# Graph gate with a quarter of its edge columns left unsorted, a pipelined ball norm, and attention vectors folded into the projection

### Which function is being tuned?

```python
xn = _layernorm(x, axis=-1)
# ball norm: h = logmap0(proj(xn)), a row factor from the length of each row of xn
# first graph attention
xt = jnp.matmul(xn, weight).reshape(-1, heads, out_ch)
alpha_l = jnp.einsum('ehd,hd->eh', xt[row], attn_l)
alpha_r = jnp.einsum('ehd,hd->eh', xt[col], attn_r)
...
# gate: 131072 edges, 4 heads x 4 experts
h = (x_flat @ W_gat).reshape(M, HEADS, NUM_EXPERTS)
a_src = (h * att_src).sum(-1)
a_dst = (h * att_dst).sum(-1)
e = leaky_relu(a_src[src] + a_dst[dst], negative_slope=0.2)
e_max = segment_max(e, dst)
ee = exp(e - e_max[dst])
denom = segment_sum(ee, dst)
agg = segment_sum(h[src] * (ee / denom[dst])[:, :, None], dst)
```

### Which lines change?

Of the 1024 columns of edges only 768 (`S1`) are given places and sent; the sorted list shrinks from 132 to 100 groups. The other 256 (`SU`) are taken as they come by a new loop of 32 groups between the two blocks of the gate. There a step's destinations can lie anywhere: the selection has the 128 lanes twice and 25 tiles of four heads (100 columns) instead of one window's 24, and every message matmul goes over all 1152 sum columns (512, 512 and 128) instead of 128. The selection pattern over the columns is made by eight compares of 1152 instead of one operation on 8 x 128. Sends by block are now 64 (ball norm), 32 (first attention), 64, 512, 32 and 64 (gate). The ball norm's loop is unrolled with two buffers, so that neighbouring groups overlap, and its PSUM is doubled. In the first attention the attention vectors are multiplied into eight more columns of the projection weight, and ScalarE takes the rows out of PSUM, instead of products and reductions on VectorE for every group.

```diff
-SG = 132
+TH = 25
+SU = 256
+S1 = S0 - SU
+SG = 100
...
-    chunks = S0 // CHUNK
+    chunks = S1 // CHUNK
...
-                    send(nc, pool, places, 96)
+                send(nc, pool, places, 64)
...
+                measure(0)
+                measure(1)
+                normalise(0)
+                for i in range(NG):
+                    if i + 1 < NG:
+                        normalise(i + 1)
+                    ratio(i)
+                    if i + 2 < NG:
+                        measure(i + 2)
+                    shrink(i)
...
+                root(0)
+                root(1)
+                lengths(0)
+                for i in range(NG):
+                    logarithm(i)
+                    evacuate(i, 0)
+                    if i + 1 < NG:
+                        lengths(i + 1)
+                    if i + 2 < NG:
+                        root(i + 2)
+                    evacuate(i, 1)
...
-                send(nc, pool, places, 64)
+                send(nc, pool, places, 32)
...
+                    for c in range(KD):
+                        last = nc.tensor.matmul(pr[:, n % 8, 0:D + 2 * H0], k.XT[:, c, n * P:(n + 1) * P], w[:, c, :], start=c == 0, stop=c == KD - 1)
...
+                    last = nc.scalar.activation(row[:, i % 2, t, :], pr[:, n % 8, 0:R0], ACT.Copy)
...
-                    send(nc, pool, places, S0 - places.done)
+                    send(nc, pool, places, S1 - places.done)
...
+            UG = SU // U0
...
+                    def turn_rows(g):
+                        landed.wait(dve, g)
+                        selected.wait(dve, after(g, -1), 1)
+                        for k2 in range(2):
+                            nc.vector.tensor_scalar(rpick[:, k2], row[:, g[1] % 2], lane[:, k2:k2 + 1], None, ALU.is_equal).then_inc(turned.sem, 1)
...
+                        for u in range(U0):
+                            last = nc.vector.tensor_scalar(pick[:, g[1] % 2, u, :], along[:], steps(ulo, g, 1, u), None, ALU.is_equal)
...
+                    def select(g):
+                        turned.wait(pe, g, 2)
+                        sel_used.wait(pe, after(g, -1), 1)
+                        for u in range(U0):
+                            for k2 in range(2):
+                                for r in range(3):
+                                    last = nc.tensor.matmul(psel[:, u // 4, u % 4 * TH * GH:(u % 4 + 1) * TH * GH], rpick[:, k2, u * P:(u + 1) * P],
+                                                            uT3[:, r, k2, :], start=k2 == 0 and r == 0, stop=k2 == 1 and r == 2)
+                        last.then_inc(selected.sem, 1)
+
+                    def scatter(g):
+                        picked.wait(pe, g, 1)
+                        widened.wait(pe, g, 1)
+                        for u in range(U0):
+                            for r in range(3):
+                                for c0, c1 in ((0, 512), (512, 1024), (1024, RL)):
+                                    last = nc.tensor.matmul(sums[0:RW, c0:c1], wide[:, g[1] % 2, r, u, :], pick[:, g[1] % 2, u, c0:c1],
+                                                            start=False, stop=False, skip_group_check=True)
+                        last.then_inc(scattered.sem, 1)
+
+                    def body(g):
+                        select(after(g, 1))
+                        scatter(g)
```

More of the change, by code:

```diff
@@ L252, in places_phase @@
         s = Scope(nc, es, "pl")
[L253 to L262, removed]
+        si = s.sb("si", [P, S1], I32)
+        di = s.sb("di", [P, S1], I32)
+        ti = s.sb("ti", [P, 2, S1], I32)
+        w = s.sb("w", [P, S1])
+        hi = s.sb("hi", [P, S1])
+        member = s.sb("member", [P, NW, S1 + 1])
+        run = s.sb("run", [P, 2, S1 + 1])
+        one = s.sb("one", [P, S1 + 1])
+        place = s.sb("place", [P, S1])
+        moves = s.sb("moves", [P, S1, 4])
         windows = s.sb("windows", [1, SG + 2, 4], I32)
-        junk = s.sb("junk", [P, S0])
+        junk = s.sb("junk", [P, S1])
         empty = s.sb("empty", [P, SG, 3])
@@ L360, in _, with ball_norm_phase @@
                 nc.vector.tensor_copy(windows[:], off[:]).then_inc(placed, 1)
-def layernorm_phase(nc, k, name, src, keep=None, scale=None, shift=None, ball=None, places=None):
+def ball_norm_phase(nc, k, ball, places):
     with ExitStack() as es:
-        s = Scope(nc, es, name)
+        s = Scope(nc, es, "ln0")
         stats = s.sb("stats", [P, GT, 6])
[L370 to L389, removed]
@@ new lines, in ball_norm_phase @@
+        mv = s.sb("mv", [P, 2, GT, 2])
+        sd = s.sb("sd", [P, 2, GT])
+        rows = s.sb("rows", [P, 2, GT, D])
+        inner = s.sb("inner", [P, 2, GT, D])
+        pt = s.ps("pt", [P, 2, KD, 1024])
+        sq = s.sb("sq", [P, D])
+        n2 = s.sb("n2", [P, 2, GT])
+        nrm = s.sb("nrm", [P, 2, GT])
+        z = s.sb("z", [P, 2, 8, GT])
+        stats_ready, sd_ready, rows_ready, squared, norms, ratios, logs, inner_ready, order, aorder = (s.sem(n) for n in (
+            "stats_ready", "sd_ready", "rows_ready", "squared", "norms", "ratios", "logs", "inner_ready", "order", "aorder"))
@@ L391, in layernorm_phase, with _, measure @@
+        turned, evacuated = [s.sem(f"turned{j}") for j in range(2)], [s.sem(f"evacuated{j}") for j in range(2)]
         with nc.Block() as block:
+            @block.gpsimd
+            def _(pool):
+                send(nc, pool, places, 64)
             @block.vector
             def _(dve):
-                stats_ready.open(dve)
-                rows_ready.open(dve)
                 chain = Chain(dve, order)
[L397 to L400, removed]
+                def measure(i):
+                    b = i % 2
+                    if i > 0:
+                        dve.wait_ge(stats_ready, i)
@@ L415, in _ @@
[L415 to L440, removed]
@@ new lines, in ratio @@
+                def ratio(i):
+                    c, c2, top, r = (z[:, i % 2, j, :] for j in range(4))
+                    dve.wait_ge(norms, i + 1)
+                    chain(nc.vector.tensor_scalar_min(c, nrm[:, i % 2], MAXNORM))
+                    chain(nc.vector.tensor_scalar(r, c, -1.0, 1.0, ALU.mult, ALU.add))
+                    chain(nc.vector.reciprocal(r, r))
+                    chain(nc.vector.scalar_tensor_tensor(top, c, 1.0, r, ALU.add, ALU.mult))
+                    nc.vector.tensor_tensor(c2, c, c, ALU.mult).then_inc(ratios, 1)
+                    dve.wait_ge(ratios, i + 1)
@@ new lines, in shrink @@
+                def shrink(i):
+                    c, c2, top, r, ser, m = (z[:, i % 2, j, :] for j in range(6))
+                    chain(nc.vector.tensor_scalar_max(r, nrm[:, i % 2], MIN_NORM))
+                    chain(nc.vector.reciprocal(r, r))
+                    chain(nc.vector.tensor_scalar(ser, c2, 1.0 / 7, 1.0 / 5, ALU.mult, ALU.add))
+                    chain(nc.vector.tensor_tensor(ser, ser, c2, ALU.mult))
+                    chain(nc.vector.scalar_tensor_tensor(ser, ser, 1.0 / 3, c2, ALU.add, ALU.mult))
+                    chain(nc.vector.tensor_scalar(m, c, 0.05, None, ALU.is_lt))
+                    dve.wait_ge(logs, i + 1)
+                    chain(nc.vector.scalar_tensor_tensor(top, z[:, i % 2, 6, :], 0.5, r, ALU.mult, ALU.mult))
+                    chain(nc.vector.scalar_tensor_tensor(ser, ser, 1.0, top, ALU.add, ALU.subtract))
+                    chain(nc.vector.tensor_tensor(ser, ser, m, ALU.mult))
+                    chain(nc.vector.tensor_tensor(top, ser, top, ALU.add))
+                    dve.wait_ge(rows_ready, i + 1)
+                    if i >= 2:
+                        dve.wait_ge(turned[1], KD * (i - 1))
+                    for t in range(GT):
+                        last = nc.vector.tensor_scalar(inner[:, i % 2, t, :], rows[:, i % 2, t, :], top[:, t:t + 1], None, ALU.mult)
+                    last.then_inc(inner_ready, 1)
@@ L448, in _ @@
                 chain = Chain(act, aorder)
[L449 to L470, removed]
@@ new lines, in root, with lengths @@
+                def root(i):
+                    act.wait_ge(stats_ready, i + 1)
+                    if i >= 2:
+                        act.wait_ge(rows_ready, i - 1)
+                    nc.scalar.activation(sd[:, i % 2], mv[:, i % 2, :, 1], ACT.Sqrt, bias=k.eps[:, 0:1]).then_inc(sd_ready, 1)
+                def lengths(i):
+                    act.wait_ge(rows_ready, i + 1)
+                    if i >= 2:
+                        act.wait_ge(inner_ready, i - 1)
+                    for t in range(GT):
+                        last = nc.scalar.activation(sq[:], rows[:, i % 2, t, :], ACT.Square, accum_out=n2[:, i % 2, t:t + 1])
+                        if t + 1 < GT:
+                            chain(last)
+                    last.then_inc(squared, 1)
+                    act.wait_ge(squared, i + 1)
+                    nc.scalar.activation(nrm[:, i % 2], n2[:, i % 2], ACT.Sqrt).then_inc(norms, 1)
@@ L472, in _ @@
+                root(1)
```

(255 more changed lines are left out.)

153 lines of the change are left out of this document (97 added, 56 removed).

### Where does the old version spend its time?

The page is one execution under the profiler, slowest core; times in us unless marked ns, Lnnn a source line. Parts: engine busy times, 40 slices in busy tenths (PEclk is TensorE's granted clock), DMA queues, the critical chain, the costliest instruction groups (busy, mean ns, idle before and its releaser), DMA issues. The chain is left out here.

```text
span 9234.8 us, 146190 instructions
## 1 busy us (share of the span) xinstructions
PE 6596.3 (71%) x38037; PEld 4441.2 (48%) x38038; DVE 5932.0 (64%) x10124; ACT 2645.8 (29%) x5520; POOL 4202.9 (46%) x4080
## 2 busy tenths in 40 slices
PE   1278842288886317688667888888888888788595
PEld 1234422277775312266444555555555555455363
DVE  5536641166666668877647888888888888623133
ACT  3004421155553101044312333333333333222121
POOL 4747777677777700000105555555555555200202
PEclk8689975599997559999888999999999999899897
DMA  1200000122222150000035555555555555400222
GB/s 51 59 11 3 3 2 6 43 55 55 55 54 46 31 152 0 0 1 0 12 137 160 168 167 165 166 168 168 165 166 167 167 167 167 114 38 5 105 73 83
DMA packets 583931, 774.49 MB, mean 84 GB/s; under 512 B 205924, under 2 KB 436822, under 8 KB 582094
## 3 DMA queue, kind: packets, MB, share of 16 engines
q0 software_dynamic: 212672, 480.18, 20.1%
q1 hardware_dynamic: 371152, 293.07, 10.8%
HBM read 674.07 MB, written 99.92 MB: 84 GB/s over the span
## 5 line engine op out<-in xcount | busy, mean ns | idle before, releaser
L2643 POOL DMA_INDIRECT kept_XT<-ktable,edge_coli x1248 | 1299.1, 1041 | 1051.3 <-PE edge_pacc L2767 706.7
L1325 POOL DMA_INDIRECT gate_gs<-gate_stable,gate_idx x1056 | 1119.4, 1060 | 356.9 <-issue 336.7
L239 POOL DMA_INDIRECT gate_slots<-places_chunk x1024 | 1052.3, 1028 | 346.3 <-issue 310.4
L2734 PE MATMUL edge_pq<-kept_X,edge_MT 128*128 x3312 | 962.3, 424 | 62.3 <-issue 33.7
L2844 ACT ACTIVATE sums_acc<-edge_pacc x1632 | 638.4, 391 | 1138.4 <-PE edge_pacc L2767 1119.4
L2767 PE MATMUL edge_pacc<-kept_XT,edge_M 128*128 128x264 f32 x2448 | 924.2, 465 | 0.0
L2734 PEld LDWEIGHTS edge_pq<-kept_X,edge_MT 128*128 128x128 f32 x3312 | 508.7, 191 | 481.1 <-issue 473.2
L2766 PE MATMUL edge_pacc<-edge_zb 128*128 128x264 bf16 x1632 | 489.3, 300 | 195.1 <-DVE kept_XT L2963 180.0
L2643 POOL DMA_INDIRECT edge_rest<-ktable,edge_coli x416 | 442.7, 1064 | 314.0 <-PE edge_pacc L2767 198.5
L2900 DVE TENSOR_TENSOR kept_XT<-kept_XT,edge_pep 128x1024 f32<-128x1024 f32 x312 | 381.1, 1222 | 191.4 <-PE edge_pep L2714 172.1
L2907 DVE TENSOR_TENSOR kept_XT<-kept_XT,edge_pq 128x512 f32<-128x512 f32 x622 | 413.0, 685 | 136.9 <-PE edge_pq L2734 118.6
(11 more groups left out here) (608 smaller groups left out, 13250.5 us busy)
## 6 DMA issues: line engine op xcount, KB each, us to landing
edge_attr<-in_edge_attr SPq DMA_DIRECT2D x1664, 32.0 KB
gate_row<-gate_rows SPq DMA_DIRECT2D x134, 256.0 KB
early_experts<-gate_y SPq DMA_DIRECT2D x98, 256.0 KB, 2.2
combine_y<-early_experts SPq DMA_DIRECT2D x28, 896.0 KB, 9.4
edge_mask<-step_mask SPq DMA_DIRECT2D x824, 28.2 KB
kept_XT<-ktable,edge_coli POOLq DMA_INDIRECT x1248
gate_gs<-gate_stable,gate_idx POOLq DMA_INDIRECT x1056
gate_slots<-places_chunk POOLq DMA_INDIRECT x1024, 2.1
```

The source lines that it names most:

```text
L239: nc.gpsimd.indirect_dma_start(places.slots, bass.IndirectOffsetOnAxis(ap=places.chunk[:, c % 3, u, 3:4].bitcast(I32), axis=0), places.chu ...
L1325: nc.gpsimd.indirect_dma_start(gs[:, g[1] % 2, u, :], None, stable, bass.IndirectOffsetOnAxis(ap=idx[:, g[1] % 2, u:u + 1], axis=0)).then_ ...
L2643: nc.gpsimd.indirect_dma_start(kv(g, h)[:, n % HG, H1:], None, ktable, bass.IndirectOffsetOnAxis(ap=coli[:, g[1] % 2, n:n + 1], axis=0)).t ...
L2734: last = nc.tensor.matmul(pq[:, m, j % 2 * D:(j % 2 + 1) * D], MT[:, q % 2, j, :], qf[:, bass.ds(r[0], D)], start=True, stop=True)
```

### How fast was the old version?

| what | value |
| --- | --- |
| time, median of 3 runs | 9245.0 us (9241.77 to 9257.21) |
| the profiled execution | 9236.45 us, span 9234.8 us |
| granted TensorE clock, mean | 0.882 |
| busy: PE / DVE / POOL / ACT | 71% / 64% / 46% / 29% |
| ball norm | 98 to 244 us |
| projection of the first attention | 244 to about 335 us |
| second mixer stage | 645 to about 1345 us |
| first block of the gate | 1419 to about 1765 us |
| second block of the gate | about 1765 to 3260 us |

### What happened to the run time?

Run time went down by 2.4%.

The kernel after takes 9024.2 us (median of 4 runs, 9008.3 to 9030.4) against 9243.4 us before (4 runs): a ratio of 0.976, 95% interval 0.9748 to 0.9772. The profiled execution has a span of 9020.9 us, 213.9 us less than before, at a mean granted clock of 0.909.

A forecast was written before the change was run, and what follows sets the result against it. GpSimd was taken to bound the kernel around the change, with TensorE binding the new loop. The terms -240 - 350 + 537 - 45 - 13 - 11 sum to -122 us, hence 9120 us, range 9050 to 9190.

The forecast's parts named there:

- the price of a matmul: New loop on TensorE: 512 columns about 0.25 us at full clock, 128 columns 0.078; 24 sets make 13.9 us a group.
- the term for the new loop: Between the gate's blocks: 32 groups at 16 us plus 25 for filling and draining, about 537 us added.
- Filling and draining: New loop of the gate: 25 us on top of its 32 groups.
- the projection: First attention: the changed projection saves about 11 us.
- the ball norm: VectorE and ScalarE, busy 73 of 146 us each in turn, overlap: about 100 us, so 45 saved.
- That TensorE would bind, and at which clock: New loop: TensorE binds at about 16 us a group, with the clock near 0.98.
- The way to slower: New loop keeps half clock (0.57): about 32 us a group, loop 1050, kernel about 9635 us; chance of slower 0.07.
- VectorE's busy time: New loop: 7.0 us a group plus the compares and the wider selection, about 14 us.
- The sends of the gate's first block: Gate's first block: 192 fewer sends save about 243 us, less a few for new tables: about 240.
- the 32 groups taken out: Gate's second block: 32 groups without experts, 11.0 us each and bound by GpSimd's gathers, removed: about 350 us saved.
- the placing: Placing of the edge columns, on 768 columns: saves about 13 us.

### Why was the prediction wrong?

The change made the kernel faster as forecast, by 219 us where 122 were forecast, and the time of 9024 us lies below the range of 9050 to 9190.

**The main cause of the outcome.** A send takes about 1.3 us of GpSimd's queue: 206 instructions, nearly all of them sends, filled 261 us of the gate's first block before, while the other engines had next to nothing to do. The change takes 256 of the 1024 sends away. In the gate's first block, which waited for the last of them, that is 247 us (353 before, 106 after). In exchange 32 of 132 groups of gathers, 11.0 us each and bound by GpSimd, become 32 groups of 13.8 us bound by TensorE, plus filling and draining: 352 us less in the old loop and 466 more in the new. Together that is 247 + 352 - 466 = 133 us. With the old norm and projection put back, the kernel was also 133 us faster than before; that includes 14 us from the placing of fewer columns, and in its profiled execution the unchanged stages behind the gate were 26 us longer. The ball norm and the projection bring the other 85 us, but only because 64 sends have left their stages: without the gate's part, with all the sends in place, they brought 11.

**The new loop: the step that failed.** The step is the price of a matmul in the term for the new loop. The prediction priced a set of three message matmuls (512, 512 and 128 columns) at 0.25 + 0.25 + 0.078 = 0.578 us, added 2 to 3.7 us for the 48 small matmuls that select a group's destination logits, and had TensorE at about 16 us a group and the loop at 537 us. Measured were 0.495 us a set, 2.28 us of selections, 13.8 us a group and 466 us. Filling and draining, forecast at 25 us, took 466 - 32 x 13.83, or 24. This term alone is 70 of the 97 us that the forecast missed by; the projection adds 19 and the ball norm 8.

Both prices were read from the wrong kind of row. The 0.25 was half of a third of this block, in the timeline of the kernel before, at a granted clock of 0.50:

```profile
1790.92 1.51 PE L1469 MATMUL gate_sums<-gate_zero 128*120 128x512 bf16 x3 [20.49 <-DMA gate_b<-in_L_ffn_b]
```

The 1.51 us hold the whole of the last matmul, which is drawn 0.64 us long. The starts are (1.51 - 0.64)/2, or 0.44 us apart, and half of that is 0.22 us; in the new loop 512 columns cost (0.495 - 0.057)/2, or 0.22 us. The 0.078 was a mean over the whole second block, over groups at a granted clock of 0.98 and groups at 0.57, and over bursts of 24 that each hold their last matmul in the same way. With the messages of the new loop cut into nine pieces of 128 columns the piece cost 0.057 us and the kernel took 9026 us, against 9024 without the cuts, so it was the reading of the rows, not an overhead of short matmuls, that made the price too high.

The Trainium skill has two figures for this, on its page "TensorE: Matmul & The Clock Gate", section "Back-to-back issue gap": N/2.4 + 2.5 ns at the full clock, about 56 ns for 128 columns, for an isolated matmul, and a sustained 81 ns for 128 columns in a stream where each has its weight load. In the loop with nine pieces every matmul has its weight load, and the trace agrees with the first figure (57 ns), not with the second; here the measurement decides.

**That TensorE would bind, and at which clock: right.** TensorE was busy for 390 of 390 us, at a granted clock of 1.00, and VectorE waited 35 us there for TensorE's selections. The way to slower, a loop that stays near half clock, did not happen: the first block of messages took 13.94 us, those after it 11.87. VectorE's busy time, forecast at 14 us, was 11.7 us a group: both engines were priced about 2 us too high, so the order between them held.

**The sends of the gate's first block, the 32 groups taken out and the placing: right.** 240, 350 and 13 us were forecast, 247, 352 and 14 measured.

**The ball norm and the projection: the right direction, sized too small.** Overlap in the ball norm was forecast to save 45 us and saved 53: the stage takes 93 us with VectorE busy for 74 of them. The projection was forecast at 11 us, a term for which the prediction gave no working, and the first attention became 30 us shorter. The windows view of the kernel before, the whole projection and one of its groups:

```profile
244.00:335.00 91.00, 53.58 (x196) 43.50 (x196) 68.84 (x35) 1.12 (x1) 63.85 (x67) 0.77 0.30 82
267.00:277.00 10.00, 9.29 (x28) 7.35 (x28) 9.93 (x6) 0.00 (x0) 7.56 (x9) 0.67 0.35 96
```

VectorE was busy for 9.93 of the 10 us of a group, so it set the pace, and TensorE waited for it at a granted clock of 0.77. With VectorE out of the loop TensorE sets the pace: it runs at 0.88, needs 45.4 us for the seven groups, 6.5 us each, and the stage up to the first gather takes 60 us instead of 90.

**What stays open.** All that follows the gate, where nothing was changed, took 16 us longer in the profiled execution. Most of that lies in the stretch from the edge stage to the routing, which took 3678 us before and 3689 after, and 3683 to 3699 us in the three other kernels, none of which touches it. It looks like a spread of single executions and is not explained here.

### What carries over to other kernels?

When work that runs in the background of several stages is cut, look at each of those stages again: here a pipelined norm and a lighter projection were worth 11 us together while the sends in their stages set the end, and 85 us once a part of the sends had gone. A swap of one engine's queue time for another's columns can pay even where it multiplies the arithmetic by nine, as long as the receiving engine is idle and its clock comes up with the work, as it did here, to 1.00. Price a stream of matmuls from rows at a full queue and one clock, or from the distance between starts; a mean over two clocks, or the length of a short burst divided by its count, overstates it.

### What was not expected of the hardware?

A 128-column bf16 matmul costs 0.057 us in a full queue even with a weight load before each one; nine of them cost 0.51 us, against 0.495 us for 512, 512 and 128 over the same 1152 columns.

While some of VectorE's bf16 operations run, the eight compares of 1152 elements among them, GpSimd's gathers get slower. The timeline of the kernel after, in its first group of the new loop:

```profile
1442.35 1.01 POOL L1332 DMA_INDIRECT gateu_gs<-gate_stable,gateu_idx  x1 [0.30 <-issue]
...
1442.71 3.53 DVE L1408 TENSOR_SCALAR gateu_pick<-gate_along,gate_ulo 128x1152 bf16<-128x1152 f16 x8 [0.24 <-DVE gateu_hot L1404]
...
1443.65 1.41 POOL L1332 DMA_INDIRECT gateu_gs<-gate_stable,gateu_idx  x1 [0.30 <-issue]
1445.37 1.25 POOL L1332 DMA_INDIRECT gateu_gs<-gate_stable,gateu_idx  x1 [0.31 <-issue]
...
1446.92 0.94 POOL L1332 DMA_INDIRECT gateu_gs<-gate_stable,gateu_idx  x1 [0.30 <-DVE gateu_idx L1374]
...
1447.95 1.79 DVE L1424 TENSOR_TENSOR gateu_wide<-gateu_hotx,gateu_m 128x960 bf16<-128x960 bf16 x3
1448.17 1.26 POOL L1332 DMA_INDIRECT gateu_gs<-gate_stable,gateu_idx  x1 [0.30 <-issue]
...
1449.89 13.94 PE L1467 MATMUL gate_sums<-gateu_pick,gateu_wide 128*120 128x512 bf16 x72 [8.69 <-DVE gateu_wide L1424]
```

A gather that falls wholly under the eight compares takes 1.25 to 1.41 us, and the one under the bf16 products of L1424 takes 1.26, where 0.94 us is the usual length. It costs next to nothing here, since GpSimd waits for VectorE in this loop. The Trainium skill's page "SBUF — State Buffer", section "SBUF: two separate sides", says that GpSimd can't write the descriptors of its DMAs while an operation of VectorE in a two-port mode holds the port pair that they share. The slower gathers agree with that, but no run here isolates it or shows the mode of these operations.
